# A gated attention layer: other arithmetic in the feed-forward normalisation, another order of loads at the border

**Profile.** One profiled execution on the slowest core, in us unless ns is written; L12 is line 12 of the kernel. 1 busy time (PEld: TensorE's weight loads), 2 busy tenths in 40 slices (PEclk: granted clock), 3 DMA queues, 4 the chain that ended last, 5 costly groups with the idle time before them and its releaser, 6 DMA issues.

```text
span 1321.1 us, 29143 instructions
## 1 busy us (share of the span) xinstructions
PE 1258.0 (95%) x12579; PEld 980.2 (74%) x12579; DVE 822.5 (62%) x1471; ACT 487.2 (37%) x855; POOL 188.3 (14%) x202
## 2 busy tenths in 40 slices
PE   6999999999999999999999999969979999999996
PEld 5798888989898988888898889858834544445442
DVE  5255536546663763765466367426778989889894
ACT  3344443432333333323323323322335444454442
POOL 0000000000000000000000000002124445445441
PEclk9899999999999999999999999988989999999998
DMA  5143424332232323233222333232434434444342
GB/s 177 42 158 112 136 54 142 90 87 62 70 95 61 106 63 87 63 96 106 61 69 67 82 78 101 67 104 69 137 112 108 108 92 112 108 102 114 93 96 60
DMA packets 182384, 123.85 MB, mean 94 GB/s; under 512 B 123184, under 2 KB 148304, under 8 KB 182128
## 3 DMA queue, kind: packets, MB, share of 16 engines
q1 hardware_dynamic: 182256, 121.98, 33.9%
HBM read 79.87 MB, written 19.40 MB: 75 GB/s over the span
## 4 chain that ended last, share of the span: by engine, by line
PE 68%; DVE 21%; POOL 5%; issue 3%; DMA 2%; ACT 1%; SPq 0%; POOLq 0%; DVEq 0%; ACTq 0%
PE m_banks L1127 16%; PE m_banks L1129 15%; PE m_banks L1128 15%; PE m_banks L1263 7%; PE bank L1220 6%; DVE um L970 5%; DVE u L967 5%; POOL uround L607 4%; PE bank L1198 3%; PE m_banks L1335 2%; PE bank L1236 2%; DVE h L948 2%; DVE o_sb L1104 1%; DVE hs L949 1%; DVE base L943 1%
## 5 line engine op out<-in xcount | busy, mean ns | idle before, releaser
L1127 PE MATMUL m_banks<-ctxT_hi,wkT_hi 128*128 128x362 f32 x512 | 172.9, 338 | 15.4 <-DVE ctxT_lo L845 15.4
L845 DVE TENSOR_TENSOR ctxT_lo<-bank,ctxT_hi 128x512 fp32r<-128x512 f32 (+1 forms) x96 | 62.9, 655 | 175.6 <-ACT ctxT_hi L640 175.6
L899 DVE TENSOR_SCALAR kmap<-m_banks,mask_cur 128x512 f32<-128x512 f32 (+1 forms) x192 | 132.4, 745 | 63.0 <-PE m_banks L1263 63.0
L1128 PE MATMUL m_banks<-ctxT_lo,wkT_hi 128*128 128x362 f32 x512 | 169.0, 330 | 0.0
L1129 PE MATMUL m_banks<-ctxT_hi,wkT_lo 128*128 128x362 f32 x512 | 168.6, 329 | 0.0
L729 ACT ACTIVATE kT<-m_banks,bias_col 128x361 f32<-128x361 f32 x128 | 71.8, 563 | 241.3 <-PE m_banks L1129 241.3
L1127 PE MATMUL m_banks<-wvT_hi,ctxT_hi 128*128 128x512 f32 (+1 forms) x384 | 158.4, 412 | 1.4 <-DVE kmap L899 1.0
L1039 DVE TENSOR_TENSOR vones<-m_banks,bv_bc 128x512 f32<-128x512 f32 (+1 forms) x96 | 66.2, 691 | 146.1 <-PE m_banks L1129 146.1
L1129 PE MATMUL m_banks<-wvT_hi,ctxT_lo 128*128 128x512 f32 (+1 forms) x384 | 151.9, 395 | 0.0
L1128 PE MATMUL m_banks<-wvT_lo,ctxT_hi 128*128 128x512 f32 (+1 forms) x384 | 151.9, 395 | 0.0
L1362 PE MATMUL m_banks<-wgvT,hT 128*128 128x512 bf16 x544 | 125.9, 382 | 7.5 <-DMA hT<-hq 7.5
(11 more groups left out here) (139 smaller groups left out, 2041.3 us busy)
## 6 DMA issues: line engine op xcount, KB each, us to landing
ctx_nat<-in_ctx SPq DMA_DIRECT2D x32, 512.0 KB, 5.0
w_stage<-in_L_ffn_w_gv SPq DMA_DIRECT2D x32, 512.0 KB, 4.0
w_stage<-in_L_ffn_w_out SPq DMA_DIRECT2D x16, 512.0 KB, 4.6
ctx_nat<-in_ctx SPq DMA_DIRECT2D x32, 210.0 KB, 5.3
x_nat<-in_x SPq DMA_DIRECT2D x8, 800.0 KB
attn_scratch<-attn_sb SPq DMA_DIRECT2D x32, 200.0 KB, 3.4
attn_in<-attn_scratch SPq DMA_DIRECT2D x25, 256.0 KB, 3.0
x_in<-in_x SPq DMA_DIRECT2D x25, 256.0 KB, 3.2
```

The lines of the kernel that those rows point to most:

```text
L899: nc.vector.tensor_scalar(kmap[0:n, kmap_tile(b, j), half * 512:(half + 1) * 512].rearrange("p (k f) -> p k f", k=2), m_banks[0:n, 2 * hal ...
L1127: nc.tensor.matmul(out_, lh, rh, start=(k == 0), stop=False)
L1128: nc.tensor.matmul(out_, lh, rl, start=False, stop=False)
```

**Timings so far.**

- median of 3 runs: 1324.89 us (1323.68 to 1326.9)
- the profiled execution's own time: 1322.83 us
- its span: 1321.1 us
- granted TensorE clock, mean: 0.985
- TensorE busy: 1258.0 us (95%)
- VectorE busy: 822.5 us (62%)
- ScalarE busy: 487.2 us (37%)
- GpSimd busy: 188.3 us (14%)
- chain that ended last: PE 68%, DVE 21%, POOL 5%, issue 3%, DMA 2%, ACT 1%

**Computes.**

```python
def _layernorm(x, eps=1e-05):
    return (x - mean(x)) / sqrt(var(x) + eps)

def _L0_ffn_ref(x, w_norm, w_gv, w_out):          # EPS 1e-5, QB 127
    residual = x
    h = x * rsqrt(mean(x * x) + EPS) * w_norm
    value, gate = split(_bitlinear(h, w_gv))      # _bitlinear: rows scaled by QB / max|row|, rounded;
    u = value * silu(gate)                        # weights rounded to -1, 0, 1 times their mean magnitude
    return residual + _bitlinear(u, w_out)

x = x + tanh(g_xattn) * attention(_layernorm(x), ctx, ctx, mask, ...)
x = x + tanh(g_ffn) * _L0_ffn_ref(_layernorm(x), w_norm, w_gv, w_out)
```

**Patch.** Both roots are taken from the variance at once, by one power on two elements; the normalised row `y` is no longer made, and the weighted row `h` is centred but not scaled. Its maximum is multiplied by the second root afterwards. The residual row `base` is a line in `x1`, with a scale and a bias for each row, and is made by ScalarE, which no longer takes the square. The maxima of u are taken over 1024 columns at once. At the border the biases and the first two tiles are loaded ahead of the gate weights and of sample B-3's stores, the bias is scaled behind that sample's value copies, and the first six pairs of gate and value products alternate between two pairs of banks.

```diff
-                first = (2, 4, 2, 4, 6)[n] if n < 5 else (2, 4, 6)[(n - 2) % 3]
+                first = (2, 4)[n % 2] if n < 6 else (6, 2, 4)[n % 3]
...
-                    def load_first_half():
-                        load_gate_value(0)
+                    def load_first():
                         sp.wait_ge(qmap_mm, NG * NP)
                         for dst, n in ((bo_bc, "L0_xattn_bo"), (wn_bc, "L0_ffn_w_norm")):
                             sp.dma_start(dst, a[n].partition_broadcast(P)).then_inc(bias_ld, 16)
                         for t in range(2):
                             load_tile(t)
+                        load_gate_value(0)
...
+                            if b == B - 3:
+                                load_first()
                             if b >= 2:
                                 store_attn(b - 2)
...
                                 sp.wait_ge(w_st, ((g - SUM_GROUPS) * GB + r + 1) * 16)
-                            if b == B - 3:
-                                load_first_half()
...
-                    def power(t, k):
-                        pool.wait_ge(ln, t * LN_STEPS + 4 + 2 * k)
-                        pool.tensor_tensor(rs[:, k, 1:2], rs[:, k, 0:1], minus_half[:, 0:1], ALU.pow).then_inc(pow_ok, 1)
+                    def powers(t):
+                        pool.wait_ge(ln, t * LN_STEPS + 5)
+                        pool.tensor_tensor(rs[:, 1, 0:2], rs[:, 0, 0:2], minus_half[:, 0:2], ALU.pow).then_inc(pow_ok, 1)
...
-                    def square(t):
-                        act.wait_ge(ln, t * LN_STEPS + 5)
-                        nc.scalar.activation(hround, y, ACT.Square, accum_out=rs[:, 1, 2:3]).then_inc(sq_ok, 1)
+                    def base_row(t):
+                        act.wait_ge(line_ok, t + 1)
+                        nc.scalar.activation(base[:, t % UN, :], x1, ACT.Identity, scale=line[:, 0:1], bias=line[:, 1:2]
+                                             ).then_inc(base_ok, 1)
...
+                        if t:
+                            dve.wait_ge(base_ok, t)
                         link(nc.vector.scalar_tensor_tensor(x1, wo_bank(t)[:], gates[:, 2:3], xb, ALU.mult, ALU.add))
                         link(nc.vector.bn_stats(bn[:], x1))
                         link(nc.vector.bn_aggr(mv[:], bn[:]))
                         link(nc.vector.tensor_scalar(rs[:, 0, 0:1], mv[:, 1:2], EPS, None, ALU.add), False)
-                        dve.wait_ge(pow_ok, 2 * t + 1)
-                        link(nc.vector.tensor_scalar(y, x1, mv[:, 0:1], rs[:, 0, 1:2], ALU.subtract, ALU.mult), False)
-                    def mean_square(t):
-                        dve.wait_ge(sq_ok, t + 1)
-                        link(nc.vector.tensor_scalar(rs[:, 1, 0:1], rs[:, 1, 2:3], 1.0 / H, EPS, ALU.mult, ALU.add), False)
-                        nc.vector.scalar_tensor_tensor(base[:, t % UN, :], y, gates[:, 3:4], x1, ALU.mult, ALU.add).then_inc(base_ok, 1)
+                        link(nc.vector.tensor_scalar(rs[:, 0, 1:2], mv[:, 1:2], 1.0 + EPS, EPS * EPS, ALU.mult, ALU.add), False)
+                    def scales(t):
+                        dve.wait_ge(pow_ok, t + 1)
+                        nc.vector.tensor_scalar(line[:, 0:1], rs[:, 1, 0:1], gates[:, 3:4], 1.0, ALU.mult, ALU.add)
+                        nc.vector.tensor_scalar(line[:, 1:2], rs[:, 1, 0:1], mv[:, 0:1], minus_gate[:, 0:1], ALU.mult, ALU.mult
+                                                ).then_inc(line_ok, 1)
...
-                        dve.wait_ge(pow_ok, 2 * t + 2)
-                        link(nc.vector.scalar_tensor_tensor(h, y, rs[:, 1, 1:2], wn_bc, ALU.mult, ALU.mult))
+                        link(nc.vector.scalar_tensor_tensor(h, x1, mv[:, 0:1], wn_bc, ALU.subtract, ALU.mult))
...
-                        link(nc.vector.tensor_scalar(hs[:, 1:2], hs[:, 0:1], EPS, None, ALU.max))
+                        link(nc.vector.tensor_scalar(hs[:, 1:2], hs[:, 0:1], rs[:, 1, 1:2], EPS, ALU.mult, ALU.max))
...
-                        dve.wait_ge(u_ok, n + 1)
-                        nc.vector.tensor_reduce(um[:, j:j + 1], u[:, cols], AX_X, ALU.max, apply_absolute_value=True).then_inc(um_step, 1)
+                        if j % 2:
+                            dve.wait_ge(u_ok, n + 1)
+                            nc.vector.tensor_reduce(um[:, j // 2:j // 2 + 1], u[:, (j - 1) * 512:(j + 1) * 512], AX_X, ALU.max,
+                                                    apply_absolute_value=True).then_inc(um_step, 1)
...
                             t = b - (B - 2)
-                            if t == -1:
-                                scale_bias()
...
+                            if t == -1:
+                                scale_bias()
...
                             products(0, 2)
+                            products(0, 3)
                         reciprocals(b)
                         for w in range(2):
                             attn_rows(b, w)
-                    products(0, 3)
                     u_scale(0)
-                    mean_square(2)
+                    scales(2)
...
-                        elif n < 4:
+                        elif n < 6:
                             pe.wait_ge(u_ok, n - 1)
-                        elif n == 4:
+                        elif n == 6:
                             pe.wait_ge(attn_ok, 4 * B)
```

More of the change, by code:

```diff
@@ L124, in flamingo_gated_layer @@
             c1 = sb("c1", [P, UN])
-            um = sb("um", [P, JB])
+            um = sb("um", [P, JB // 2])
+            line = sb("line", [P, 2])
+            minus_gate = sb("minus_gate", [P, 1])
             us = sb("us", [P, 4])
@@ L150, in flamingo_gated_layer @@
             attn_in, x_in = sb("attn_in", [P, 2, KC, P]), sb("x_in", [P, 2, H])
-            xb, x1, y, h = (sb(n, [P, H])[:] for n in ("xb", "x1", "y", "h"))
+            xb, x1, h, wn_bc = (sb(n, [P, H])[:] for n in ("xb", "x1", "h", "wn_bc"))
             aT = (sb("aT_hi", [P, KC, P], F32R)[:], sb("aT_lo", [P, KC, P], F32R)[:])
@@ L161, in flamingo_gated_layer @@
             room("qmap_rest", NP * GQ - HID)
-            wn_bc = sb("wn_bc", [P, H])[:]
-            room("qT_rest", KC * GQ - H)
+            room("qT_rest", KC * GQ)
             mask_nat = recip[0:B, 0:SK]
@@ L220, in flamingo_gated_layer @@
             hT_ld, uT_ld = ([sem(f"{n}_ld{i}") for i in range(2)] for n in ("hT", "uT"))
-            at_hi, hq_ok, sg_ok, sq_ok, uq_ok = (sem(n) for n in ("at_hi", "hq_ok", "sg_ok", "sq_ok", "uq_ok"))
-            at_lo, ln, c1_ok, u_ok, um_step, us_ok, c2_ok, base_ok, o_ok = (sem(n) for n in (
-                "at_lo", "ln", "c1_ok", "u_ok", "um_step", "us_ok", "c2_ok", "base_ok", "o_ok"))
+            at_hi, hq_ok, sg_ok, base_ok, uq_ok = (sem(n) for n in ("at_hi", "hq_ok", "sg_ok", "base_ok", "uq_ok"))
+            at_lo, ln, hs_ok, c1_ok, u_ok, um_step, us_ok, c2_ok, line_ok, o_ok = (sem(n) for n in (
+                "at_lo", "ln", "hs_ok", "c1_ok", "u_ok", "um_step", "us_ok", "c2_ok", "line_ok", "o_ok"))
             xb_ok, pow_ok, uround_ok = (sem(n) for n in ("xb_ok", "pow_ok", "uround_ok"))
-            LN_STEPS = 12
+            LN_STEPS = 10
             def active(i, lag):
@@ L597, in _ @@
                     for i in range(NTILE + 2):
-                        if i == 2:
-                            power(i, 0)
                         if active(i, 2):
@@ L609, in _ @@
                         if active(i, 0):
-                            if i != 2:
-                                power(i, 0)
-                            power(i, 1)
+                            powers(i)
                         if active(i, -1):
@@ L761, in group @@
                                 if b >= B - 2:
-                                    square(b - B + 2)
+                                    base_row(b - B + 2)
                                     take_in(b - B + 3)
@@ L787, in _ @@
                     silu(0, 3)
-                    square(2)
+                    base_row(2)
                     take_in(3)
@@ L801, in _ @@
                         if active(i, 0):
-                            square(i)
+                            base_row(i)
                         if active(i, -1):
@@ L917, in scale_bias @@
                         nc.vector.tensor_scalar(bo_bc, bo_bc, gates[:, 2:3], None, ALU.mult).then_inc(bo_ok, 1)
+                        nc.vector.tensor_scalar(minus_gate[:], gates[:, 3:4], -1.0, None, ALU.mult).then_inc(bo_ok, 1)
                     ln_done = [0]
@@ L948, in weighted @@
-                        link(nc.vector.scalar_tensor_tensor(h, y, rs[:, 1, 1:2], wn_bc, ALU.mult, ALU.mult))
+                        link(nc.vector.scalar_tensor_tensor(h, x1, mv[:, 0:1], wn_bc, ALU.subtract, ALU.mult))
                         link(nc.vector.tensor_reduce(hs[:, 0:1], h, AX_X, ALU.max, apply_absolute_value=True), False)
                     def rounded(t):
-                        dve.wait_ge(ln, t * LN_STEPS + 8)
```

(12 more changed lines are left out.)

**After the run.** Run time went up by 1.4%.

The changed kernel takes 1344.5 us (median of 4 runs, 1342.04 to 1345.74) against 1325.89 us before (4 runs, 1323.68 to 1327.24): 1.014 times, 95% interval 1.0128 to 1.0153. It is slower, by about 19 us.

A forecast was written before the change was run, and what follows sets the result against it. The prediction took one wait in the last attention group and the feed-forward loop to bound the kernel. Gains of 14 + 2.5 + 4 + 7 = 27.5 us gave about 1297 us, range 1288 to 1307.

The forecast's parts named there:

- only its 7.5 us of gaps can be had: I take 7 over the whole loop: Feed-forward loop: VectorE sheds 2.2 us of 13.8 a tile, but TensorE is busy 292.5 of 300 us; gain 7 us.
- The bound: Feed-forward loop: TensorE, already busy 292.5 of 300 us, limits the gain to its gaps of 7.5 us.
- The way named for a slower end: Gate activations held up half a microsecond in each of 25 tiles, border wait moved to tile loads: about 1337 us; chance 0.03.
- The border's first term: Last attention group: early small loads and later bias scaling remove TensorE's wait, 14 us, and about 2.5 us of lost clock.
- The border's second term: Border up to 985 us: no normalised row, no square ahead of the second root, tile 1 on free banks; gain 4 us.

**Why the prediction was wrong.**

The prediction was 1297 us, 27.5 us faster; the kernel became 19 us slower.

The main cause: in the loop, ScalarE makes the residual row between the first and the second gate activation, and that row needs two factors which VectorE makes only behind the first product (a block of values times its gate activation), which itself needs the first activation. The two engines wait for each other in turn. From the first to the second product of a tile 3.03 us pass instead of 2.13, VectorE idles 1.98 us there, and a tile takes 15.06 us instead of 13.81; the whole loop got 27.9 us longer. With only the residual row moved behind the activations the kernel took 1300.4 us, 44 us less than the changed kernel.

**The step that failed** is "only its 7.5 us of gaps can be had: I take 7 over the whole loop". That term came out as a loss of 27.9 us. The step summed VectorE's work and set it against TensorE's, took work that leaves VectorE to leave the chain, and put the row's new place in ScalarE's order at nothing. The work did leave: VectorE is busy 11.16 us a tile (222.34 of 300 us, times 15.06) instead of 12.27, 1.1 less where 1.3 was forecast. But two of the pieces taken out, the first maximum and the residual row (0.69 and 0.66 us on the chain), had covered the time in which ScalarE took the square and the next tile in. Taking them out uncovered that time; giving the row to ScalarE with a factor from VectorE made it longer. The work ahead of the first product, the normalised row and its wait for the root, gave back almost nothing either: from the start of GpSimd's rounding to the first product 3.97 us became 3.92. Before, VectorE's path to that product (root, normalised row, output row) ended last, but only 0.09 us behind the path over ScalarE's conversion and first activation; without the root, that second path ends last, and VectorE waits 1.39 us for it.

**The bound was right, and could be reached.** The forecast took TensorE as the floor of the loop. With the residual row moved, the chain of the loop is TensorE alone and a tile takes 13.15 us, 0.66 less than before: the loop took 321.6 us instead of 335.6, a gain of 14 rather than 7. The gaps that the forecast counted (7.5 of 300 us) undersized it, since stalls also hide in what the profile counts as busy: a product's record is 379 ns long, while 16 products on the chain of that loop take 3.45 us, 216 ns each, so the records overlap. With the row moved at the border as well, a tile's busy time on TensorE is 13.04 us (277.72 of 280 us, times 13.15) where it was 13.47 (292.54 of 300 us, times 13.81), for the same products. That kernel took 1296.0 us, next to the 1297 forecast, and that is in part luck: by its profiled execution the loop gave 15.7 us where 7 were forecast, the border's first stage 14.4 where 16.5 were, and its second nothing where 4 were.

**The way named for a slower end was nearly the true one.** It had ScalarE wait for the line factors, at half a microsecond a tile, for roots queued behind the rounding on GpSimd. The wait was there, 0.9 us a tile between the two products; its reason in the loop was the first product, not the root: with the factors made ahead of that product, VectorE waited 0.39 us for the root and a tile fell to 13.81 us, the whole to 1315.6. It was given a chance of 0.03, though the diff shows both engines' orders and the wait could be followed through one tile.

**The maxima** over 1024 columns add 0.40 us behind the second product (two of 1.22 us for three of 0.69, and dearer small operations). They are not the cause: with the maxima alone put back to 512 columns the kernel took 1358.8 us, because the first short maximum delays the factors that ScalarE waits for. A maximum takes 686 ns over 512 columns and 1220 over 1024, so joining two of them saves 0.15 us. The Trainium skill's page "VectorE: DVE Perf Modes", in the section on the TRN2 errata, gives (N + 151) / 0.96 ns for another operation, an fp32 tensor_tensor add; by that an estimate for 512 and 1024 columns is 691 and 1224 ns, and these maxima come within 5 ns of it.

**The border's first term held.** The wait of 14.1 us for the bias behind the gate-weight loads is gone, and the clock from 890 to 910 us is 1.00 instead of 0.74. Up to the first gate product 14.5 us are gained of the 16.5 forecast (14 of wait, 2.5 of clock); a gap of 2.8 us in TensorE's issue, new there, is more than the rest. With the border's new order of loads and bias scaling alone, the kernel before took 1316.9 us against 1326.0.

**The border's second term had the wrong sign.** 4 us were to come from less work behind the first gate product; the stage to the first output product grew by 3.9 us. It is the same mutual wait: the first activation of tile 1 stood behind the residual row of tile 2, for whose factors ScalarE stood 11.3 us, as their root was now queued behind the rounding of tile 0 (there the root is the reason). With the row moved there too, the stage took 33.5 us, as before the change (33.2), but no less; TensorE's wait for the attention rows, 6.2 us before, is still 4.3. So that term is zero in the best of these kernels.

**What to carry to other kernels.**

Work taken off a busy engine is gained only where nothing else ends at the same moment: follow one period on all engines, and see what the removed piece had covered. When a row moves from one engine to another, look at what stands behind it in the new engine's order; a row that nobody needs soon belongs behind the work that the chain waits for. An engine that waits in turn with another shows as two waits in the profile, each naming the other, with both engines idle and neither full.

**What was unexpected of the hardware.**

A ScalarE row of 512 columns with scale and bias from memory takes 0.815 us, where the square and the copy with constants take 0.618 and 0.615. The Trainium skill's page "ScalarE: Activation LUTs", in the section "What ACT_TABLE_LOAD costs", gives 186 + 0.833 N ns and 93 ns more for each pointer operand: an estimate of 799 ns with two, 613 with none, and the trace agrees within 16 ns.

With the small loads moved ahead, TensorE stood 2.5 to 2.9 us in the products of keys and values at about 870 to 880 us with no semaphore that the profile shows to wait for ("issue"), in five of the six kernels that have the early loads; in the sixth it was 0.6 us, and in the kernel before, the only one without them, there is no such gap. The traces have a candidate: in all six, TensorE goes on 1.2 to 1.5 us behind the end of a 16 KB packet on the DMA queue that the profile calls "instruction" (in the changed kernel the packet runs from 870.54 to 871.67 us, and TensorE starts again at 873.12). That packet came 26.2 to 28.4 us behind the one ahead of it, where in the kernel before it came after 24.8 us and ended at 866.5 us, as these products began. This points at instructions that arrive late while the loads run; no run shows it, as none kept the early loads and spaced them out.
